# Moving two PSUM-to-SBUF copies of a chunked attention loop from VectorE to ScalarE

## The diff under test

The plain copies of k and of v become ScalarE stages of their own (`e1a`, `e2a`). The two products stay on VectorE, and each of them now waits for the ScalarE copy that stands before it, so that the two reads of `ps_tr` follow each other. `ffw`, the later copy `vtm_prev`, and the first mixing step now wait for `e2a` in place of `e2`; the state update waits for `e1a` in place of `e1`. The transpose of v still waits for `e1`.

```diff
-                e1 = st("vector", DVE, [t1, m_bgl], [
-                    lambda e: e.tensor_copy(ktm, ps_tr[:, 0:1024]),
+                e1a = st("scalar", ACT, [t1], [
+                    lambda e: e.copy(ktm, ps_tr[:, 0:1024])])
+                e1 = st("vector", DVE, [t1, e1a, m_bgl], [
                     (lambda e, bb=bb: e.tensor_tensor(
                         kbtm.rearrange("p (h t) -> p h t", h=4),
                         ps_tr[:, 0:1024].rearrange("p (h t) -> p h t", h=4),
...
-                e2 = st("vector", DVE, [t2], [
-                    lambda e: e.tensor_copy(vtm, ps_tr[:, 0:1024]),
+                e2a = st("scalar", ACT, [t2], [
+                    lambda e: e.copy(vtm, ps_tr[:, 0:1024])])
+                e2 = st("vector", DVE, [t2, e2a, m_bgl], [
                     (lambda e, bb=bb: e.tensor_tensor(
                         vbtm.rearrange("p (h t) -> p h t", h=4),
                         ps_tr[:, 0:1024].rearrange("p (h t) -> p h t", h=4),
...
-                ffw = st("tensor", PE, [e2, state["m_vtmprev"], state["psu_free"],
+                ffw = st("tensor", PE, [e2a, state["m_vtmprev"], state["psu_free"],
...
-                state["m_vtmprev"] = st("vector", DVE, [e2, exh], [
+                state["m_vtmprev"] = st("vector", DVE, [e2a, exh], [
...
-                mA = st("vector", DVE, [cm, e2, m_bgl, state["m_clamp"]], [
+                mA = st("vector", DVE, [cm, e2a, m_bgl, state["m_clamp"]], [
...
-                    su_mm = st("tensor", PE, [u2_ev, e1, state["pso_free"]] + m_supd, [
+                    su_mm = st("tensor", PE, [u2_ev, e1a, state["pso_free"]] + m_supd, [
```

## The computation

```python
q = silu(causal_dwconv(x @ Wq, conv_q)); k = ...; v = ...      # [B, L, 4 heads, 256]
beta = sigmoid(x @ Wb)
q = l2norm(q); k = l2norm(k)
v_beta = v * beta[..., None]
k_beta = k * beta[..., None]
A = k_beta @ k.T                                   # within a chunk
T = inv(eye + tril(A, -1))
u = T @ v_beta;  w = T @ k_beta
# scan over chunks:
u_i = u_i - w_i @ S
o_i = q_i @ S + attn @ u_i
S = S + k_i.T @ u_i
local_short = causal_dwconv(v, fir_short)          # 3 taps
local_long  = causal_dwconv(v, fir_long)           # 31 taps
o = wg * o + (1 - wg) * (p0 * v + p1 * local_short + p2 * local_long)
```

## The kernel as it stood

| | before |
|---|---|
| median of 2 runs | 2885.6 us (2881.81 to 2889.38) |
| the profiled execution's own time | 2884.55 us |
| its span, slowest core | 2883.0 us |
| spans of the 8 cores | 2870.6 to 2883.0 us |
| mean granted TensorE clock of the cores | 0.659 to 0.664 of full speed |
| TensorE matmul busy | 1248.7 us (43%) |
| VectorE busy | 894.0 us (31%) |
| ScalarE busy | 516.9 us (18%) |
| chain that ended last: TensorE, DMA, VectorE, ScalarE, issue | 27%, 25%, 25%, 12%, 10% |
| the four chunks of the first block | about 460 to 740 us |

### Its profile

How to read it: one execution, slowest core, us unless ns; L and a number is a source line. 1 busy time by engine, 2 the same in 40 slices (tenths; PEclk the granted TensorE clock), 3 DMA queues, 4 the chain that set the end, 5 groups by cost and what they waited for, 6 DMA issues and landing times.

```text
span 2883.0 us, 16981 instructions; the slowest of 8 cores (2870.6 to 2883.0 us)
## 1 busy us (share of the span) xinstructions
PE 1248.7 (43%) x5208; PEld 553.6 (19%) x5208; DVE 894.0 (31%) x1680; ACT 516.9 (18%) x759; POOL 120.7 (4%) x232
## 2 busy tenths in 40 slices
PE   1223424444454434444454443444454443344454
PEld 0001102222211111222211111222221111222211
DVE  1002343444201253444201224544301224444401
ACT  0002112111212212111212111111212211111121
POOL 0110000000010000000010000000000010000000
PEclk9999665655576765655575675555576676655567
DMA  7441220000033220000033230000033230000023
GB/s 182 74 79 26 37 33 0 0 1 0 11 55 62 40 37 0 1 0 1 1 54 62 37 47 4 0 1 1 0 45 72 29 48 11 0 0 0 1 40 69
DMA packets 38650, 83.95 MB, mean 29 GB/s; under 512 B 5084, under 2 KB 5503, under 8 KB 38438
## 3 DMA queue, kind: packets, MB, share of 16 engines
q0 software_dynamic: 32624, 65.14, 15.6%
q1 hardware_dynamic: 5942, 17.74, 1.7%
HBM read 139.60 MB, written 8.39 MB: 51 GB/s over the span
## 4 chain that ended last, share of the span: by engine, by line
PE 27%; DMA 25%; DVE 25%; ACT 12%; issue 10%; DVEq 0%; ACTq 0%; POOLq 0%; POOL 0%
DMA w_str<-wf_a 8%; DVE y_blk L574 7%; DMA z_blk<-wmod 5%; PE ps_o L712 3%; DMA w_str<-wk 3%; DMA w_str<-wq 3%; DMA w_str<-wf_w 3%; DMA w_str<-wv 2%; ACT Pp L924 2%; PE ps_g L933 2%; PE ps_o L615 2%; ACT h_blk L509 2%; PE ps_p L909 1%; ACT Qp L927 1%; DVE st L475 1%
## 5 line engine op out<-in xcount | busy, mean ns | idle before, releaser
L540 PE MATMUL ps_p<-h_blk,w_str 128*128 128x512 bf16 x384 | 134.9, 487 | 210.3 <-ACT z_blk L554 63.4
L574 DVE SCALAR_TENSOR_TENSOR y_blk<-z_blk,convw_sb,y_blk 128x512 bf16<-128x512 bf16 x288 | 194.0, 745 | 3.8
L1112 DVE TENSOR_SCALAR y_blk<-y_blk,gates_fm 128x512 bf16<-128x512 bf16 x32 | 11.3, 353 | 498.0 <-ACT y_blk L1108 498.0
L540 PE MATMUL ps_q<-h_blk,w_str 128*128 128x512 bf16 x384 | 138.0, 497 | 0.0
L941 DVE TENSOR_TENSOR Rt<-Rt,ps_g 128x512 bf16<-128x512 bf16 x96 | 65.9, 687 | 208.1 <-PE ps_g L933 208.1
L933 PE MATMUL ps_g<-Rt,Pp 128*128 128x128 bf16 x384 | 56.1, 300 | 128.4 <-ACT Qp L927 113.4
L924 ACT CAST Pp<-ps_p 128x512 bf16<-128x512 f32 x96 | 56.3, 586 | 295.5 <-PE ps_q L916 273.7
L712 PE MATMUL ps_o<-wo_sb,ofm_sb 128*128 128x512 bf16 x256 | 92.9, 542 | 22.4 <-ACT ofm_sb L709 22.4
L503 PE MATMUL ps_tr<-eye_sb,y_blk 128*128 128x128 bf16 x256 | 32.4, 306 | 155.7 <-ACT y_blk L493 115.2
L540 PEld LDWEIGHTS ps_p<-h_blk,w_str 128*128 128x128 bf16 x384 | 37.1, 111 | 300.2 <-issue 286.6
L1080 POOL DMA_DIRECT2D w_str<-wf_w x32 | 16.9, 528 | 1609.9 <-PE ps_q L1089 1490.7
(11 more groups left out here) (223 smaller groups left out, 2349.2 us busy)
## 6 DMA issues: line engine op xcount, KB each, us to landing
w_str<-wf_a POOLq DMA_DIRECT2D x64, 256.0 KB, 3.7
z_blk<-wmod POOLq DMA_DIRECT2D x32, 384.0 KB, 4.2
x_tm<-x SPq DMA_DIRECT2D x1, 8192.0 KB, 31.1
w_str<-wq POOLq DMA_DIRECT2D x32, 256.0 KB, 3.8
w_str<-wk POOLq DMA_DIRECT2D x32, 256.0 KB, 3.7
w_str<-wv POOLq DMA_DIRECT2D x32, 256.0 KB, 3.7
w_str<-wf_w POOLq DMA_DIRECT2D x32, 256.0 KB, 3.7
out<-x_tm SPq DMA_DIRECT2D x4, 2048.0 KB, 6.6
```

Of the source, the lines that this page charges most:

```text
L540: (lambda e, g=g, mh=mh, hb=hb, pp=pp: e.matmul(pp[:, 0:512], halves[hb][:, 256 * (g - 4 * hb) + 128 * mh: 256 * (g - 4 * hb) + 128 * mh + ...
L574: (lambda e, g=g, j=j: e.scalar_tensor_tensor(y_blk[:, 512 * g:512 * (g + 1)], z_blk[:, 516 * g + j + 1: 516 * g + j + 513], convw_sb[:, c ...
```

## Measured

Change in run time: -0.61%.

| | before | changed |
|---|---|---|
| median, same chip | 2885.74 us (10 runs, 2881.81 to 2893.84) | 2868.71 us (11 runs, 2865.03 to 2873.83) |
| ratio, 95% interval | | 0.9939 [0.9929, 0.9950] |
| span of the profiled execution, slowest core | 2883.0 us | 2867.3 us |
| VectorE busy | 894.0 us | 875.2 us |
| ScalarE busy | 516.9 us | 547.8 us |

What follows compares the result with a forecast made beforehand. The prediction took the chunk loop to be bound by hand-overs between engines. Its terms, 7.2 - 2.0 + 13.0 = 18 us saved (0.6%), gave 2867 us, range 2858 to 2880.

Steps and rivals of the forecast that it cites:

- Copy of k behind the RMS norm: Chunks two to four of each block: ScalarE's copy ends before VectorE is free, saving 0.60 us 12 times, 7.2 us.
- Copy of k in a block's first chunk: No norm hides ScalarE's copy there: the product starts later, some 0.5 us lost, 4 times, 2.0 us back.
- Copy of v: All 16 chunks: the transform starts 1.27 us after the copy does instead of 2.08, 0.81 us less each, 13.0 us.
- Everything behind is serial and should move forward with it: Work after the moved copies: claimed to start earlier by the whole gain, 18 us, 0.6% of the time.
- The strongest way to be wrong: Chunk loop: TensorE's granted clock falls from 0.57 to about 0.54, matmuls grow some 28 us, time about 2890 us.

## Afterwards

### Why the prediction was right, and where it was lucky

The forecast was 2867 us, in a range of 2858 to 2880; measured were 2868.71 us, a ratio of 0.9939 [0.9929, 0.9950].

**The main cause.** The stretch at the head of the sixteen chunks, from the start of k's transposes to the start of the forward Fourier transform of v, went from 153.8 to 136.1 us, 17.7 us less. Of these, 13.2 come from v's half: the transform no longer waits for the product of v, only for its copy. The other 4.5 come from k's half: the copy of k left VectorE's queue, where it stood between the RMS norm and the product. The rest of the chunks kept its length in sum, so 17.0 us arrived.

**Copy of k behind the RMS norm.** Said: the copy costs VectorE 0.60 us in 12 of 16 chunks, and on ScalarE it is done before VectorE is free. The trace has it so: from the start of k's transposes to the start of v's it was 7.52 us and is 6.92 in most of these chunks. Two in the last block came out at 7.2 to 7.3 us, so that the twelve together gave 6.5 us where 7.2 were forecast.

**Copy of k in a block's first chunk.** Said: nothing hides ScalarE's longer copy there, 0.5 us lost, 4 times. Measured: 3.15 us became 3.66.

**Copy of v.** Said: the transform stops waiting for the product and waits 1.27 us instead of 2.08 from the copy's start. Measured 1.26; from v's transposes to the transform 3.19 us became 2.37, 16 times. That is 13.2 us where 13.0 were forecast. Together the three terms made 18 us by the prediction and 17.7 us by the traces.

**What counts is who waits for what, not VectorE's total load.** VectorE's busy time fell by 18.8 us, which invites the other reading. Two kernels rule it out. With both copies left on VectorE and only the transform's wait cut to the copy, VectorE was as busy as ever (894.3 us), the stretch up to the transform was again 17.6 us shorter, and the time fell (ratio 0.9978 [0.9968, 0.9988]). With both copies on ScalarE but the transform waiting for the product too, VectorE was at 875.2 us and nothing was gained (1.0009 [0.9999, 1.0018]). For v the move to ScalarE was even the lesser choice up to the transform: 13.2 us less with the copy on ScalarE, 18.1 with it left on VectorE and the wait split.

Each product waits for ScalarE's copy although it reads and does not write the shared tile. The Trainium skill, "PSUM — Partial Sum Buffer" (Terms), says that two engines on the same bank and the same quadrant of partitions at once are an error, reads against reads included. No run here lets both read at once, so that the wait is needed is not shown.

**"Everything behind is serial and should move forward with it."** This step failed as a rule and held here by cancellation, which was luck: nothing in the prediction worked it out. What stands behind does not keep its length. TensorE's granted clock in the loop of chunks (0.57 on average in the first block) is a mixture of stretches at 1.2 and at 2.4 GHz, and with each edit other matmuls stood in the fast ones. In the changed kernel the part of the chunk with the output projection came out 4.4 us shorter and the rest of the chunk 5.1 us longer, net 0.7 us, so that the sixteen chunks kept 17.0 of 17.7 us. With v's copy moved alone, 12.7 us were gained at the head of the chunks, and the two parts behind grew by 4.5 and 6.5 us: ratio 0.9998 [0.9989, 1.0008]. With k's copy moved alone, 5.1 us were gained and 4.4 lost: 1.0011 [1.0001, 1.0020]. The two halves of this change, each worth nothing by itself, are worth 17 us together. The same sixteen back-to-back matmuls of one output projection took 3.61 us at a granted clock of 1.00 in the changed kernel and 5.92 us at 0.60 with v's copy alone. Over all chunks, 10.8 of the 11 us that this kernel lost are matmuls that ran longer, and 0.3 are longer waits.

The Trainium skill, "TensorE: Matmul & The Clock Gate" (Part 1), puts the two levels down to a gate that opens after TensorE has been busy and closes after it has idled, on a beat that does not start with the kernel. The trace agrees on the two levels: the granted clock is 0.50 or 1.00 in every stretch of its clock record, 1.2 or 2.4 GHz. On the rest the traces are divided. Such a beat would scatter the cores that run one program, and in the changed kernel it may be what does: the loops of sixteen chunks took 1196.1 to 1205.6 us on one chip. In the kernel before they took only 1217.3 to 1219.9 us, on two chips. What in this loop decides which stretches are fast was not tried.

**The strongest way to be wrong** was named as a lower mean clock, 0.54 in place of 0.57, with a time of 2890 us. The danger was of the right kind, but the mean clock does not show it: it hardly moved (0.56), and with v's copy alone it stood at 0.660 over the whole program, against 0.659 for the kernel before on the same chip, while 11 us of the local gain were lost. It matters which matmuls get the fast stretches, those on the chain or those beside it.

**What stays open.** With only the wait split on VectorE the loop was 12.2 us shorter and the cores' mean 9.0 us lower, but the median of the slowest core fell by only 4.7 us: it stood 9.7 us above the mean of all cores, against 5.5 us in the kernel before. In the one profile of that kernel the slowest core also had the longest loop, 1213.6 us where others had down to 1202.1; whether that is the rule is not shown. Nor was the pairing tried that the local gains suggest, k's copy on ScalarE with v's left on VectorE and its wait split. On another chip, in 4 runs, the change gave 0.9946 [0.9929, 0.9962], and the loop was 19.2 us shorter, about as on the first chip.

### What to carry to other kernels

Give a consumer a wait of its own for the one result it reads: a stage that signals once, after two instructions, makes everybody wait for both, and splitting the signal was worth as much locally as moving the copy to an idle engine. Move a copy to an engine that takes longer for it where something else hides it; in the open the copy of k cost 0.5 us each time. In a loop of short hand-overs whose matmuls run at two clock levels, as here, an ablation of one half of a change can read zero although its local gain is whole, so compare traces stretch by stretch (the order of the matmuls is the ruler) before believing a ratio near 1.

### What was not expected of the hardware

- A local gain of 12.7 us can vanish from the total: with v's copy alone on ScalarE, the parts of the chunks in which no instruction had moved grew by 11 us, through the granted clock (0.60 against 1.00 over the output projection of the third chunk).
- This belongs to the kernel and is not noise between runs: the loop of sixteen chunks took 1218.6 and 1218.4 us in the kernel before on two chips, and 1201.5 and 1199.3 in the changed one, though the cores of the changed kernel differ among themselves by up to 10.5 us in one run.
- The chips differ outside the loop: the kernel before took 17.6 us more there on one chip than on another, 5.5 us of it ahead of the transposes that precede the first projections (they start at 251.0 and at 256.5 us).
